# The place of the second tile's one-hot in the first edge stage of a graph network

**Profiler page.** One profiled execution on the slowest core, in us unless ns is written; L12 is line 12 of the kernel. 1 busy time (PEld: TensorE's weight loads), 2 busy tenths in 40 slices (PEclk: granted clock), 3 DMA queues, 4 the chain that ended last, 5 costly groups with the idle time before them and its releaser, 6 DMA issues. The chain is left out here.

```text
span 3326.1 us, 81106 instructions
## 1 busy us (share of the span) xinstructions
PE 2509.8 (75%) x25602; PEld 2179.6 (66%) x25603; DVE 2262.3 (68%) x4508; ACT 1453.7 (44%) x3683; POOL 1999.3 (60%) x2153
## 2 busy tenths in 40 slices
PE   0577777777777679999999999984777777777773
PEld 0466666666666569999999999983555565555552
DVE  8677777777777736666666666665676676666667
ACT  5344444444444347777777777761111111111110
POOL 3677777777777523333333344435777777777774
PEclk9998889888989889999999999996888878888886
DMA  5555555555555400000000000004555555555554
GB/s 140 153 166 149 157 150 158 153 151 156 155 156 150 133 2 19 19 19 19 19 19 19 19 19 19 19 20 131 173 174 172 171 171 174 171 171 172 175 171 120
DMA packets 185668, 374.10 MB, mean 112 GB/s; under 512 B 43924, under 2 KB 95514, under 8 KB 185598
## 3 DMA queue, kind: packets, MB, share of 16 engines
q0 software_dynamic: 75552, 209.66, 22.3%
q1 hardware_dynamic: 107954, 162.91, 16.4%
q10 hardware_dynamic: 2092, 0.74, 0.1%
HBM read 347.36 MB, written 25.80 MB: 112 GB/s over the span
## 5 line engine op out<-in xcount | busy, mean ns | idle before, releaser
L451 POOL DMA_INDIRECT rows<-tab_scratch,st x784 | 768.6, 980 | 262.3 <-issue 230.0
L1434 POOL DMA_INDIRECT a_rows<-tab_scratch,a_srcs x784 | 750.7, 957 | 240.8 <-issue 234.9
L1500 PE MATMUL sum_ps<-feat,a_hot 128*125 128x264 f32 x1960 | 604.5, 464 | 238.0 <-DVE feat L1592 117.9
L1500 PEld LDWEIGHTS sum_ps<-feat,a_hot 128*125 128x125 f32 x1960 | 419.3, 223 | 343.7 <-DVE feat L1592 130.4
L889 PE MATMUL z_ps<-ah,w 128*128 128x125 f16 x6400 | 553.5, 219 | 2.8 <-PEq L965 1.0
L889 PE MATMUL z_ps<-al,w 128*128 128x125 f16 x3200 | 542.5, 217 | 0.0
L889 PEld LDWEIGHTS z_ps<-ah,w 128*128 128x128 f16 x6400 | 489.5, 97 | 7.3 <-issue 7.2
L1444 ACT ACTIVATE feat<-d 128x32 f32<-128x32 f32 x196 | 44.9, 229 | 829.2 <-DVE d L1588 571.7
L505 PE MATMUL mlp_ps<-ewa,eab 128*128 128x256 f16 x788 | 207.9, 295 | 262.1 <-PEq L501 261.6
L512 PE MATMUL sum_ps<-rows,hot 128*125 128x256 f16 x980 | 292.6, 299 | 118.2 <-PEq L539 113.6
L1041 ACT ACTIVATE a<-z,c_be,c_g 128x125 f32<-128x125 f32 x800 | 316.7, 479 | 144.7 <-ACTq L1039 144.7
(11 more groups left out here) (207 smaller groups left out, 5562.0 us busy)
## 6 DMA issues: line engine op xcount, KB each, us to landing
ea<-edge_t SPq DMA_DIRECT2D x394, 128.0 KB
dstb<-dst_flat SPq DMA_DIRECT2D x98, 512.0 KB, 4.1
rows<-tab_scratch,st POOLq DMA_INDIRECT x784
a_rows<-tab_scratch,a_srcs POOLq DMA_INDIRECT x784
tab_scratch<-prow SPq DMA_DIRECT2D x50, 128.9 KB
hx<-x SPq DMA_DIRECT2D x50, 125.0 KB
x_scratch<-x SPq DMA_DIRECT2D x50, 125.0 KB
hs<-tab_scratch SPq DMA_DIRECT2D x50, 125.0 KB
```

The lines of the kernel that those rows point to most:

```text
L451: pool.indirect_dma_start(rows[:, b % DEEP, k, :], None, dram["tab0"], bass.IndirectOffsetOnAxis(ap=srcs[:, c:c + 1], axis=0),).then_inc(r ...
L1434: pool.indirect_dma_start(rows[:, b % DEEP, k, :], None, dram["tab1"], bass.IndirectOffsetOnAxis(ap=srcs[:, c:c + 1], axis=0),).then_inc(r ...
L1500: ins = pe.matmul(out[:], hot[:, h, k, :], feat[:, row, k, :], start=(k == 0), stop=(k == CB - 1))
```

**Starting point.**

| what | value |
|---|---|
| median of 3 executions | 3332.57 us (3330.25 to 4389.37) |
| the profiled execution's own time | 3327.86 us |
| its span | 3326.1 us |
| busy in the span: PE, PEld, DVE, ACT, POOL | 75%, 66%, 68%, 44%, 60% |
| busy from 100 to 1180 us (1,080 us): PE, DVE, ACT, POOL | 777.94, 787.74, 442.50, 772.56 us |
| granted TensorE clock from 100 to 1180 us | 0.89 of full |

**Task.**

```python
h   = jnp.maximum(_layernorm(x), 0.0)
e   = relu(ea @ ee_w1 + ee_b1) @ ee_w2 + ee_b2      # ea: 100,000 x 64
msg = h[src] + e
agg = segment_sum(msg, dst, num_segments=6250)
h   = (1.0 + eps) * h + agg                         # then three dense layers
```

**Modification.** In `advance`, for a batch that crosses a tile bound, VectorE writes the second one-hot before it waits for the first sums and adds them. All else is as before.

```diff
                 with dve.If(end > lo + 1):
+
+                    extra_hot(b - 1, end - 1)
                     add(1 - s, lo)
-                    extra_hot(b - 1, end - 1)
                     low_parts(1 - s)
                     low_activations(s)
```

**Forecast.** The TensorE and VectorE chain would gain 50 to 88 us, but GpSimd's gathers cap this at 31 us of waiting plus 15 us of lag, about 46; with some waits surviving, 38 us, giving 3295 us, range 3279 to 3322.

**After the run.** New time over old: 0.9901, so faster.

| what | before | after |
|---|---|---|
| median | 3333.01 us (8 executions) | 3297.76 us (8 executions, 3295.3 to 3300.73) |
| ratio, after by before | | 0.9901, 95% interval 0.9889 to 0.9914 |
| span of the profiled execution | 3326.1 us | 3299.0 us |
| gathers of the first edge stage, first to last start | 104.9 to 1133.6 us | 105.1 to 1109.7 us |
| last release of rows by TensorE in that stage | 1150.1 us | 1117.1 us |

The medians differ by 35.3 us; two of the eight executions before (3561.03 and 4389.37 us) were slow ones, and the ratio, taken over fast executions alone, makes the gain 1.0%, 33 us, with an interval of 29 to 37 us. The last release of rows, the tiny matmul of line 542 that follows the last batch's sums, comes 33.0 us earlier.

The account below looks back on a forecast made before the run.

Parts of the forecast that it names:

- Two chains run side by side: First edge stage: TensorE and VectorE work through a batch beside GpSimd issuing four gathers; the change acts on the former alone.
- The work chain gains 50 to 88 us: TensorE and VectorE's chain in the first edge stage: 1.0 to 1.8 us gained at each of 49 tile crossings.
- Up to 2.3 us come out of TensorE's order, 1.0 us out of VectorE's: Per tile crossing: second matmuls follow the first at once; the one-hot's 1.04 us fall into VectorE's 1.28 us idle time.
- The gathers cap it: First edge stage: GpSimd's gather issue limits the gain to 31 plus 15, about 46 us.
- the lag behind the last gather: End of the first edge stage: estimated to end near 1155 us, 20 us after the last gather; 15 us can go.
- some waits surviving: First edge stage: because some waits remain, 38 us are expected under the cap of about 46 us.
- GpSimd's remaining 998.5 us don't change: First edge stage: GpSimd's time besides 31.2 us of waiting is gather issue and its gaps, untouched by the change.
- Where VectorE comes late, the one-hot delays the addition: Crossings with first sums already there: 1.04 us delay, at worst 49 times, 51 us, about 3384 us; held unlikely.
- Nothing is given back in the later stages: Stages after the first edge stage: they have the same program, so none of the 38 us is lost there.

**Why the prediction was right.**

The kernel was forecast at 3295 us, 38 us faster; it took 3297.76 us, 35.3 us less by the medians and 33 us less by the ratio. The main cause: at each of 49 tile crossings VectorE had written the second one-hot behind the addition of the first sums, with 0.83 us or more of idle time ahead of that addition (81.4 us in all, counted in VectorE's timeline); the edit moves the writing into that idle time and lets TensorE go on at once. That shortens the work of a crossing by 1.33 us, 65.4 us in all, measured with a quarter of the gathers left out, and GpSimd, which issues four gathers per batch, lets only 33 to 35 us of it through.

- "Two chains run side by side, and the change acts on that of TensorE and VectorE." Right. With a quarter of the gathers left out and no other change the kernel took 3330.44 us, the same as before: GpSimd did not set the pace. ScalarE's part in the first chain was not tested.
- "The work chain gains 50 to 88 us." Right: 65.4 us, with a quarter of the gathers left out.
- "Up to 2.3 us come out of TensorE's order, 1.0 us out of VectorE's." TensorE's wait for the second one-hot mostly went (113.6 us down to 19.7), but the split had not been weighed, and the larger number is worth less. The clearest measure is of VectorE: with the full change and a quarter of the gathers left out, 0.98 us of other work put behind the addition took the gain from 65.4 to 25.4 us. So 40 us hang on VectorE's time behind the addition, some 0.8 us per crossing.

  With the one-hot written ahead but TensorE held until the first addition was done, the gain was 42.4 us, and TensorE's early start is worth about the other 23 us, 0.47 us per crossing. That step took TensorE's wait for the second set from 93.6 to 34.3 us, 1.2 us per crossing. Little of it came through because what TensorE does next, the next batch's edge network, needs the low halves that VectorE makes behind the addition: TensorE's wait there (line 501 of the kernel before), without one wait of some 111 us at the stage's start, rose from 149.4 to 182.3 us, so 33 of the 59 us saved were waited again one step later.

  The clock may have a share as well: from 120 us to the last release of rows TensorE was busy for 765.7 us before the change, 737.2 us with TensorE held and 749.1 us with the full change, at granted clocks of 0.89, 0.92 and 0.91, all with three gathers. How much of the 42.4 and the 23 us is the clock's, and why it differs, isn't shown; the 40 us are free of it as far as one profiled execution of each kernel tells, with 749.6 us at 0.91 after the added work and 749.1 us without it.
- "The gathers cap it: 31.2 us of GpSimd's waiting, and 15 us of the lag behind the last gather." The mechanism was right and the second term a little too large. GpSimd's wait fell from 31.2 to 5.8 us, 25.4 us. The lag was estimated at 20 us from the page's slices; it was 15.5 us (1150.1 - 1134.6) and became 6.5 us (1117.1 - 1110.6), so it gave 9 us, not 15. The sum, 34 us, is close to the 33.0 us by which the stage ends earlier. The forecast had taken 8 us off its cap of 46 us for "some waits surviving": they took 5.8 us. The lag's term was 6 us too large, and that the other 2 us covered part of it is luck.
- "GpSimd's remaining 998.5 us don't change." Right: 1110.6 - 105.1 - 5.8 = 999.7 us after. The Trainium skill, page "Perfetto Trace Analysis", section "DMA Instruction — SWDGE (GPSIMD)", says that the profile's end of such an instruction is that of descriptor generation, not of the data's movement. By that the 0.946 us of one gather is GpSimd's own work. The traces agree: the row stays at 946 ns (median) with three or four gathers per batch, and with three gathers and the added reduction the rows landed 3.0 us (median) after the issue.
- "Where VectorE comes late, the one-hot delays the addition." It happened often: at 20 of the 49 crossings of the changed kernel, and at 27 with a quarter of the gathers left out, no idle time is left before the addition. It cost little, because before the change the idle time had been 0.83 us or more at every crossing, so that a one-hot of 1.04 us overruns it by at most 0.2 us (an estimate, 1.04 - 0.83). Summed over the crossings, what of each one-hot's 1.04 us the idle time could hold is 46.9 us of 51 (an estimate, counted from VectorE's timeline before), not far from the 40 us measured for VectorE. The prediction had read one crossing of 1.28 us; at 22 of the 49 it was under 1.04 us.
- "Nothing is given back in the later stages." Nearly. From the last release of the first edge stage to the end it was 2176.0 us before and 2181.9 us after in the profiled executions; in the other runs with a shorter stage it was 2178.3 to 2183.2 us, and in the two whose stage wasn't shorter 2176.5 and 2177.6 us. A few microseconds seem to be lost there; this is why the profiled executions differ by 27.1 us and not by 33.0. What they are wasn't tried.

**What to carry to other kernels.**

Producer work that one engine does between a wait and the next step belongs ahead of the wait, if its inputs are there: in the idle time it cost little here, even where that was shorter than the work, and the consumer need not wait for it. Before such an edit, look at how close the next resource stands: here a second chain with 31 us of waiting and a short lag behind it passed half of 65 us. And where an engine's wait is taken away, ask what that engine needs next: 1.2 us less of TensorE's idle time at a crossing was worth 0.47 us, because its next input came from the same busy engine.

**What the runs showed that wasn't expected.**

- Two engines' savings at one place are not worth alike: 1.2 us less of TensorE's wait gave 0.47 us per crossing, 0.98 us of VectorE's order gave 0.8.
- Four small instructions more in `advance`, which appears four times in VectorE's loop body, went with 97 packets of instructions in one queue in place of 43 (0.79 in place of 0.35 MB) and 31.2 us of idle time at the jump back of the outer loop. One instruction of the same length in their place left 43 packets and no such idle time. An experiment that adds instructions to a long loop can measure this instead of what it means to.
- The granted clock in the stage moved between forms that do the same matmuls: 0.89 before the change, 0.92 with TensorE held until the addition, 0.91 with the full change, all with three gathers, and TensorE was busy for 765.7, 737.2 and 749.1 us. A gain that is small beside such differences needs TensorE's busy time next to its waits.
